# Two-layer FFN over 512 tokens per block: the first layer's chunks made by matmuls of 256 columns in place of 512

**Trace summary.** The page is one execution under the profiler, slowest core; times in us unless marked ns, Lnnn a source line. Parts: engine busy times, 40 slices in busy tenths (PEclk is TensorE's granted clock), DMA queues, the critical chain, the costliest instruction groups (busy, mean ns, idle before and its releaser), DMA issues.

```text
span 1438.1 us, 21095 instructions
## 1 busy us (share of the span) xinstructions
PE 1411.5 (98%) x7879; PEld 673.3 (47%) x7879; DVE 1009.8 (70%) x2178; ACT 476.4 (33%) x622; POOL 67.9 (5%) x92
## 2 busy tenths in 40 slices
PE   6999999999999999999999999999999999999996
PEld 6544444444444444444444444444444444444442
DVE  6787786777777676786777777686786777754424
ACT  6643333233332323333233232323333233233321
POOL 0000000000000000000000000000000000000001
PEclk9999999999999999999999999999999999999998
DMA  9302010120201102020110201102020110100100
GB/s 352 110 1 62 30 46 18 62 30 30 62 1 62 30 30 62 31 47 16 62 30 30 62 2 62 30 36 56 30 59 4 62 30 30 30 1 30 30 30 30
DMA packets 76809, 65.35 MB, mean 45 GB/s; under 512 B 64160, under 2 KB 65952, under 8 KB 72736
## 3 DMA queue, kind: packets, MB, share of 16 engines
q1 hardware_dynamic: 76272, 63.71, 15.1%
q10 hardware_dynamic: 432, 0.27, 0.1%
HBM read 31.47 MB, written 16.78 MB: 34 GB/s over the span
## 4 chain that ended last, share of the span: by engine, by line
PE 96%; DVE 2%; issue 1%; ACT 0%; DMA 0%; POOL 0%; DVEq 0%; POOLq 0%; ACTq 0%
PE hps L892 45%; PE acc L921 15%; PE acc L916 15%; PE acc L917 15%; PE aux L834 1%; PE aux L865 1%; PE aux L855 1%; DMA masks_sb<-in_masks 0%; PE hps L955 0%; PE aux L949 0%; PE acc L942 0%; PE aux L1017 0%; PE aux L839 0%; DVE y L804 0%; DVE bn L795 0%
## 5 line engine op out<-in xcount | busy, mean ns | idle before, releaser
L892 PE MATMUL hps<-oT,w1hi 128*128 128x512 f16 x2040 | 607.9, 380 | 0.0
L338 ACT ACTIVATE hhi<-hps,b1S,cc 128x512 f16<-128x512 f32 x256 | 198.8, 777 | 880.4 <-PE hps L892 880.4
L590 DVE TENSOR_TENSOR hlo<-hf,hhi 128x512 f16<-128x512 f32 x256 | 177.0, 692 | 337.6 <-ACT hf L342 337.2
L892 PE MATMUL hps<-oT,w1lo 128*128 128x512 f16 x1020 | 387.1, 380 | 0.0
L917 PE MATMUL acc<-w,hhi 128*128 128x512 f16 x1016 | 385.0, 379 | 0.0
L916 PE MATMUL acc<-w,hhi 128*128 128x512 f16 x1016 | 384.9, 379 | 0.0
L892 PEld LDWEIGHTS hps<-oT,w1hi 128*128 128x128 f16 x2040 | 200.0, 98 | 241.7 <-issue 1.9
L461 DVE SCALAR_TENSOR_TENSOR scr<-xb,wrB 128x512 f32<-128x512 f32 x448 | 286.7, 687 | 0.0
L921 PE MATMUL acc<-w,hlo 128*128 128x512 f16 x1016 | 261.0, 379 | 2.2 <-DVE hlo L590 2.2
L342 ACT ACTIVATE hf<-hps,b1S,cc 128x512 f32<-128x512 f32 x256 | 196.8, 769 | 0.0
L921 PEld LDWEIGHTS acc<-w,hlo 128*128 128x128 f16 x1016 | 99.2, 98 | 122.4 <-DVE hlo L590 3.0
(11 more groups left out here) (161 smaller groups left out, 749.9 us busy)
## 6 DMA issues: line engine op xcount, KB each, us to landing
xb<-in_x SPq DMA_DIRECT2D x16, 1024.0 KB, 5.3
out_y<-y SPq DMA_DIRECT2D x15, 1024.0 KB, 3.9
w<-in_w1T SPq DMA_DIRECT2D x4, 1024.0 KB, 14.8
y<-in_w2T SPq DMA_DIRECT2D x2, 1024.0 KB, 9.3
o1b<-in_w2T SPq DMA_DIRECT2D x2, 1024.0 KB, 15.8
peb<-in_pe_parts SPq DMA_DIRECT2D x48, 32.0 KB, 4.5
w1lo<-in_wqT SPq DMA_DIRECT2D x1, 1024.0 KB, 8.3
w1lo<-in_wfc SPq DMA_DIRECT2D x1, 1024.0 KB, 11.0
```

The lines of the kernel that those rows point to most:

```text
L338: act.activation(hhi[:, s], hps[s][:, :], ACT.Relu, bias=b1S[:, j:j + 1], scale=c1).then_inc(hhi_ready, 1)
L590: dve.tensor_tensor(hlo[:, s], hf[:, s], hhi[:, s], ALU.subtract).then_inc(hlo_ready, 1)
L892: mm = te.matmul(hps[s][:, :].rearrange("p (t k) -> p t k", t=NT), w[:, c, cols_], oT[:, slot, o, :, c], start=(k == 0), stop=(k == 3 * NC ...
```

**Old kernel.**

| what | value |
|---|---|
| time, median of 3 runs | 1444.4 us (1441.61 to 1445.76) |
| time of the profiled execution | 1439.87 us |
| its span in the profile | 1438.1 us |
| mean granted TensorE clock in it | 0.992 |
| PE (TensorE matmuls) busy | 1411.5 us, 98%, 7,879 instructions |
| PEld (TensorE weight loads) busy | 673.3 us, 47%, 7,879 instructions |
| DVE (VectorE) busy | 1009.8 us, 70% |
| ACT (ScalarE) busy | 476.4 us, 33% |
| DMA | 65.35 MB, mean 45 GB/s |

**Computes.**

```python
D, dff = 512, 2048
q = x @ Wq.T + _pe(S, D)[:, None, None, :]
# attention of the heads of q among the positions of S, twice through a softmax
attn_out = out.reshape(S, H, Wd, NH * depth) @ Wfc.T
o1 = _ln(x + attn_out, g1, be1)
ffn = jax.nn.relu(o1 @ W1.T + b1) @ W2.T + b2
return _ln(o1 + ffn, g2, be2)
```

**Patch.** In `ffn1` the 12 matmuls over all four token tiles become two series of 12, the first over token tiles 0 and 1 into columns 0 to 255 of the bank, the second over tiles 2 and 3 into columns 256 to 511. Each matmul has its own load of weights, as before, so that every 128 by 128 piece of weights is loaded twice as often. The signal `ffn1_done` is given once, after the second series. `ffn1_first` and `ffn2` stay as they are.

```diff
                 if not isinstance(g, int) or g >= 2:
                     te.wait_ge(hf_ready, g - 1)
                 k = 0
-                for c in range(NC):
-                    cols_ = slice(j * P, (j + 1) * P)
-                    for w, o in ((w1hi, 0), (w1hi, 1), (w1lo, 0)):
-                        mm = te.matmul(hps[s][:, :].rearrange("p (t k) -> p t k", t=NT), w[:, c, cols_],
-                                       oT[:, slot, o, :, c], start=(k == 0), stop=(k == 3 * NC - 1))
-                        k += 1
+                cols_ = slice(j * P, (j + 1) * P)
+                for half_ in range(2):
+                    ts = slice(2 * half_, 2 * half_ + 2)
+                    k = 0
+                    for c in range(NC):
+                        for w, o in ((w1hi, 0), (w1hi, 1), (w1lo, 0)):
+                            mm = te.matmul(hps[s][:, half_ * 2 * P:(half_ + 1) * 2 * P].rearrange("p (t k) -> p t k", t=2),
+                                           w[:, c, cols_], oT[:, slot, o, ts, c], start=(k == 0), stop=(k == 3 * NC - 1))
+                            k += 1
                 mm.then_inc(ffn1_done, 1)
```

**Predicted.** The prediction took TensorE to bound the kernel, with 96% of the chain that ended last on PE. It added 10.6 us, at 3.5 ns a pair, to 1444 us and forecast 1455 us, range 1448 to 1462 us.

**Outcome.** The edit hardly moved the run time (+0.42%).

The changed kernel takes 1447.18 us (median of 8 runs, 1446.11 to 1451.44); the kernel before takes 1440.93 us (median of 8, 1438.77 to 1446.18; the three runs of the table before are among the 8). The ratio is 1.0042, 95% interval 1.0024 to 1.0060: slower by some 6 us, with 3.5 to 8.6 us in the interval.

A forecast was written before the change was run, and what follows sets the result against it.

The forecast's parts named there:

- TensorE bounds and any added cost goes in one for one: In ffn1: PE is 96% of the chain and the 3,060 matmuls never waited, so added cost lengthens the time equally.
- An earlier first half: In ffn1: nothing can be won by an earlier result, as the signal still comes after the last matmul.
- the loads stay hidden and the instructions keep pace: In ffn1: loads are hidden even behind 128 columns, so also behind 256, and the sequencer keeps that pace.
- 16 matmuls of 128 columns ahead of the FFN: Series ahead of the FFN: 57.5 ns each against 53.3 for the columns, 4.2 on top; a pair 5.9 ns more.
- the 1.2% above the ideal at 512 columns: ffn1 matmuls: excess in proportion to columns, time stays at 1444 us; strongest way to no slowdown, within 0.3% 0.17.
- The size of the cost: In ffn1: 3.5 ns taken for each pair of 256-column matmuls, 10.6 us in all.
- the 512-column rows: Twelve matmuls in 2.59 us, 215.8 ns each, about 2.5 on top; a pair 2.6 ns more, 8 us in all.
- The time that the sum was put on: Whole kernel before the change: 1444.4 us, the median of three runs, to which 10.6 us were added.

**Why the prediction was right in its mechanism and missed its range.**

**The main cause.** The changed kernel is slower because `ffn1` issues 3,060 more matmuls and each matmul costs about 2.5 ns beyond its columns, on an engine that is 96% of the chain that ended last. A matmul of 512 columns takes 215.8 ns from start to start and one of 256 takes 109.2 ns, so a pair costs 218.3 ns, 2.5 ns more; over the kernel that is 7.8 us by the distance from block to block (0.49 us for the 192 added matmuls of a block). The time rose by 6 us (interval 3.5 to 8.6), from 1440.9 to 1447.2 us. With the halves made in the second layer's matmuls instead, in 14 of 16 blocks, the kernel lost 5.5 us (interval 2.9 to 8.1) and a block 0.48 us, as here (0.49). With the loads of weights doubled and the matmuls left alone it lost nothing (ratio 0.9998, 0.9987 to 1.0009). With the two halves issued in another order it lost the same 0.49 to 0.50 us a block. With four matmuls of 128 columns for each of 512 it took 1462.5 us, 21 us more, at 55.8 ns a matmul. Whether the 2.5 ns belong to the matmul itself or to the exchange of weights that comes with each matmul here is not shown, as no matmul of these kernels goes without a load.

The Trainium skill, *TensorE: Matmul & The Clock Gate*, section "Wait — 56ns, not 53.3ns?", states a fixed cost of about 2.5 ns for each matmul at 2.4 GHz, whatever its number of columns. The rows of three sizes agree: 215.8, 109.2 and 55.8 ns are 213.3, 106.7 and 53.3 ns plus 2.5.

**That TensorE bounds and any added cost goes in one for one: right.** PE stayed 96% of the chain, the matmuls of `ffn1` still had no idle time before them, and the waits for the low part of the hidden values went from 2.2 to 2.4 us in all. An earlier first half was worth nothing, since the signal comes after the last matmul.

**That the loads stay hidden and the instructions keep pace: right.** The prediction argued this from 16 matmuls of 128 columns ahead of the FFN. It is shown by the kernel with the loads doubled (no loss), and by the one with four matmuls of 128 columns in place of each of 512, at 55.8 ns with a load each.

**That the 1.2% above the ideal at 512 columns might be in proportion to columns, with no loss: not so.** The prediction named this as the strongest way to no slowdown, gave an outcome within 0.3% a chance of 0.17, and did not build on it. At 256 columns the excess is 2.3% and at 128 it is 4.7%: it goes by the matmul.

**The size of the cost, a step that failed: too large.** The prediction had 2.6 ns a pair from the 512-column rows and 5.9 from a series of 16 matmuls of 128 columns at 57.5 ns, and took 3.5 between them, 10.6 us in all (3.5 times 3,060 is 10.7). No row gives 3.5. Measured were 2.5 ns a pair, 7.8 us in the trace and 6 us by the times; the 512-column rows alone, with the same excess for each matmul, would have given 8 us. The 57.5 ns are no reading of this kernel's cost: that series reads every second element of its tile, for weights and moving rows alike. With both operands of `ffn1` read so, matmuls of 128 columns went from 55.8 to 58.9 ns; with the moving rows alone to 56.7; with the weights alone they stayed at 55.8. Why the series itself stands at 57.5 and not at 58.9 is open. The prediction wrote in one place that the loads are hidden behind 128 columns and in another that the series may be held by its loads; loads were not what held it.

**The time that the sum was put on, the other step that failed: too high.** The sum started from 1444.4 us, the median of three runs of 1441.6 to 1445.8 us. Over eight runs, those three among them, the same kernel has 1440.93 us, over 18 others 1440.31. The profiled execution, at 1439.87 us, lay below all three and had been in view. The forecast of 1455 lies 7.8 us above the 1447.2 measured: 3.5 us of that are the base, 2.8 us the price of a pair (10.6 in place of the trace's 7.8), and the remaining 1.5 us the distance between the trace's 7.8 and the 6.2 between the medians, inside the interval. Either step put right alone would have been enough for the range, moved with the forecast: 10.6 us on 1440.9 is 1451.5, and 7.8 us on 1444.4 is 1452.2.

How far single runs lie apart goes with the granted clock in the opening. Windows of the kernel before (window, length, then busy us of PE, PEld, DVE, ACT and POOL with their instructions, granted clock, DMA share, GB/s):

```profile
20.00:60.00 40.00, 36.53 (x320) 26.11 (x319) 31.20 (x72) 28.65 (x38) 3.31 (x3) 0.93 0.71 251
60.00:1430.00 1370.00, 1362.80 (x7496) 635.69 (x7494) 963.49 (x2081) 437.36 (x571) 62.68 (x81) 1.00 0.13 35
```

and of the kernel with doubled loads, then the opening of the kernel with the halves in the second layer's matmuls, whose first block is that of the kernel before:

```profile
20.00:60.00 40.00, 36.78 (x309) 27.80 (x333) 30.96 (x72) 27.77 (x36) 3.40 (x3) 0.85 0.69 247
60.00:1430.00 1370.00, 1365.33 (x7508) 756.98 (x10541) 962.02 (x2077) 438.41 (x573) 62.22 (x78) 1.00 0.12 35
...
20.00:60.00 40.00, 35.89 (x323) 25.57 (x322) 31.78 (x71) 28.46 (x38) 3.31 (x3) 0.97 0.69 248
```

From 60 us on all three have 2.4 GHz. In the opening, where the engine pauses, the mean granted clock was 0.93, 0.85 and 0.97 (between the levels of 1.2 and 2.4 GHz), and the three reached the start of their second block at 137.42, 139.94 and 135.46 us, the later the lower the clock; from there on the first two take 86.04 us a block alike. Among 18 runs of the kernel before, those with a mean clock of 0.995 over the whole run took 1438.2 to 1438.9 us and the one with 0.987 took 1446.2. That the three runs behind the 1444.4 us had low clocks in their openings fits this and is not shown. A range around a difference of 10 us has to allow for some 4 us in the base as well.

**What to carry to other kernels.**

When TensorE bounds, count matmuls as well as columns: each, with its own load, cost about 2.5 ns beyond its columns here at 2.4 GHz, 1.2% at 512 columns, 2.3% at 256 and 4.7% at 128, while a second load of weights behind a matmul of 512 columns cost nothing. To price a size that the trace has not, take the excess from matmuls that read their operands in the same way, by starts and not by the lengths of records. And before a small difference is added to a time, look at how far single runs of the same kernel lie apart.

**What the runs showed of the hardware that was not expected.**

Matmuls of 128 columns started 55.8 ns apart with both operands read as they lie. With every second 2-byte element read as moving rows it was 56.7 ns, with the weights alone read so 55.8 ns, and with both 58.9 ns: together they cost 3.1 ns, more than the sum of the two, 0.9 ns. Loading once more the weights of the matmul ahead made no difference to matmuls of 256 columns (109.2 ns from start to start in both orders). A redundant load of 128 columns in front of each matmul of 512 left the distance between starts at 215.8 ns.
